# Two score tiles side by side in a linear-attention block: a new order on every engine, and reciprocals spread by DMA

**Profiler page.** How to read it: one execution, slowest core, us unless ns; L and a number is a source line. 1 busy time by engine, 2 the same in 40 slices (tenths; PEclk the granted TensorE clock), 3 DMA queues, 4 the chain that set the end, 5 groups by cost and what they waited for, 6 DMA issues and landing times.

```text
span 179.1 us, 8631 instructions
## 1 busy us (share of the span) xinstructions
PE 165.7 (93%) x3633; PEld 122.9 (69%) x3633; DVE 146.8 (82%) x401; ACT 132.2 (74%) x307; POOL 115.3 (64%) x208
## 2 busy tenths in 40 slices
PE   5788999799999999999999999999999999999980
PEld 4654769475588649875687568864887569757870
DVE  6659998989797988888897889798697869966793
ACT  2669988689688889779877988888977951446610
POOL 6244955462756598649976698659835894657832
PEclk9999999999999999999999999999999999999996
DMA  4894000000000001100020002000010002000121
GB/s 120 217 296 133 4 5 5 0 7 5 0 4 4 4 2 32 33 5 4 0 62 4 4 4 63 1 4 4 10 59 0 4 4 64 4 4 0 59 62 59
DMA packets 8076, 6.06 MB, mean 34 GB/s; under 512 B 347, under 2 KB 7014, under 8 KB 8038
## 3 DMA queue, kind: packets, MB, share of 16 engines
q1 hardware_dynamic: 8016, 5.51, 10.6%
q10 hardware_dynamic: 22, 0.01, 0.0%
HBM read 3.41 MB, written 2.10 MB: 31 GB/s over the span
## 4 chain that ended last, share of the span: by engine, by line
PE 65%; DVE 18%; issue 6%; POOL 5%; ACT 4%; POOLq 0%; DVEq 0%; ACTq 0%
PE bank_a L1266 10%; PE bank_s L1179 9%; PE bank_o L1207 7%; DVE qm L832 5%; PE bank_a L1075 4%; PE bank_a L1252 4%; PE bank_c L1221 4%; PE bank_c L1064 4%; PE bank_o L1201 3%; PE bank_b L1083 3%; PE bank_b L1252 3%; PE bank_a L1124 2%; PE bank_c L1056 2%; PE bank_s L1111 2%; PE bank_c L1230 2%
## 5 line engine op out<-in xcount | busy, mean ns | idle before, releaser
L797 DVE TENSOR_TENSOR sm<-bank_s,causal 128x1024 f32<-128x1024 f32 x32 | 39.0, 1220 | 9.6 <-PE bank_s L1179 9.6
L1266 PE MATMUL bank_a<-w2c,act_h 128*128 128x128 f32 x224 | 27.8, 277 | 0.1
L1266 PEld LDWEIGHTS bank_a<-w2c,act_h 128*128 128x128 f32 x224 | 26.2, 192 | 1.2 <-ACT act_h L634 0.9
L1207 PE MATMUL bank_o<-sm,vtwo 128*32 128x64 f32 x1024 | 24.4, 221 | 0.7 <-issue 0.5
L1179 PE MATMUL bank_s<-qm,kT 32*64 32x128 f32 x1024 | 22.4, 279 | 1.5 <-DVE kT L805 0.7
L1179 PEld LDWEIGHTS bank_s<-qm,kT 32*64 32x64 f32 x1024 | 15.6, 131 | 8.8 <-DVE qm L832 5.7
L444 POOL TENSOR_TENSOR qkcum<-qT,kcum 128x512 f32<-128x512 f32 x8 | 10.2, 1276 | 17.3 <-DVE kcum L813 17.3
L1207 PEld LDWEIGHTS bank_o<-sm,vtwo 128*32 128x32 f32 x1024 | 18.8, 110 | 3.4 <-issue 2.1
L1252 PE MATMUL bank_b<-hT,w1c 128*128 128x512 f32 (+1 forms) x32 | 15.6, 569 | 0.0
L1252 PE MATMUL bank_a<-hT,w1c 128*128 128x512 f32 x28 | 15.6, 637 | 0.0
L620 ACT ACTIVATE z<-t,r_t 128x128 f32<-128x128 f32 x32 | 10.3, 390 | 6.5 <-POOL r_t L410 6.5
(11 more groups left out here) (176 smaller groups left out, 442.0 us busy)
## 6 DMA issues: line engine op xcount, KB each, us to landing
y<-o_sb SPq DMA_DIRECT2D x7, 256.0 KB, 2.3
x_all<-L_attn_x SPq DMA_DIRECT2D x3, 256.0 KB, 3.1
q_sb<-L_ffn_fc_q SPq DMA_DIRECT2D x2, 256.0 KB, 4.5
s_row<-L_ffn_fc_scales SPq DMA_DIRECT2D x2, 256.0 KB, 6.7
y<-o_sb SPq DMA_DIRECT2D x2, 128.0 KB, 1.8
w_raw<-L_attn_Wk SPq DMA_DIRECT2D x1, 64.0 KB, 2.3
w_raw<-L_attn_Wq SPq DMA_DIRECT2D x1, 64.0 KB, 2.2
w_raw<-L_attn_Wv SPq DMA_DIRECT2D x1, 64.0 KB, 2.3
```

Of the source, the lines that this page charges most:

```text
L797: nc.vector.tensor_tensor(sm[c % 2][:].rearrange("p g b q -> p g (b q)"), bank_s[:].rearrange("p (g j) q -> p g (j q)", g=QUADS)[:, :, 0:B ...
L1207: last = nc.tensor.matmul(bank_o[32 * g:32 * g + 32, queries], slot(vtwo[:, G % 2, half, :], i, c, g), sm[c % 2][:, g, 2 * half + i, :], s ...
L1266: last = nc.tensor.matmul(fc2_bank(U, c)[:, tile(c)], act_h[:, i, tile(c)], w2c[:, i, :], start=i == 0, stop=i == FB - 1)
```

**Old kernel.**

| what | before |
|---|---|
| median of three runs | 180.31 us |
| profiled execution, its time / its span | 180.86 us / 179.1 us |
| PE (matmul) busy | 165.7 us, 93% |
| PEld (weight load) busy | 122.9 us, 69% |
| DVE busy | 146.8 us, 82% |
| ACT busy | 132.2 us, 74% |
| POOL busy | 115.3 us, 64% |
| chain that ended last | PE 65%, DVE 18%, issue 6%, POOL 5%, ACT 4% |

**Reference program.**

```python
def block(x):
    a = linear_attention(layernorm(x))        # causal, num / den, then @ Wo.T + bo
    x = x + layernorm(a)
    h = layernorm(x)
    f = ffn(h)                                # h + 0.5 * (silu(ln(h) @ w1 + b1) @ w2 + b2)
    return x + layernorm(f)

def linear_attention(x):                      # for each sequence of 256 and each head
    q, k, v = phi(x @ Wq.T + bq), phi(x @ Wk.T + bk), x @ Wv.T + bv
    num = causal_mask(q @ k.T) @ v            # by chunks, with a state S = sum k v carried on
    den = sum(q * cumsum(k))
    return (num / den) @ Wo.T + bo            # w1: 128 x 512 and w2: 512 x 128, dequantised
```

**Change tried.** Groups 2 to 7 keep the scores of two tiles in `bank_s`, beside each other (`score_columns`), so that two tiles' scores and two tiles' numerators follow one another on TensorE, and the mask of a tile waits for both. The order of the pieces in the loop is new on TensorE, VectorE and ScalarE, and many PSUM banks change hands, with new waits for them. The spreading of the reciprocals leaves TensorE and ScalarE for groups 2 to 7: SyncE sends each head's row eight times to a DRAM buffer with four DMAs, and reads the whole back into `rdT` with one. The diff, cut to its core:

```diff
+        wide = [nc.dram_tensor(f"wide{i}", [TILES, P, P], F32) for i in range(2)]
...
 
 
         def a_bank(U):
-            return bank_c[:] if U <= LAST else score_bank(3)
+            if U > LAST:
+                return score_bank(3)
+            return bank_a[:] if 0 < U < LAST else bank_c[:]
+
+        def z_bank(U):
+            if U > LAST:
+                return score_bank(3)
+            return bank_b[:] if 0 < U < LAST else bank_c[:]
 
         def fc1_bank(U, i):
+            if U < LAST - 1:
+                return (bank_c, bank_b, bank_a, bank_b)[i][:]
             if U < LAST:
-                return bank_a[:] if i % 2 == 0 else bank_b[:]
+                return (bank_a, bank_b)[i % 2][:]
             return score_bank(i) if i < 3 else bank_b[:]
 
         def xT_bank(G):
             return (bank_b, bank_o, bank_b)[G][:] if G < 3 else bank_c[:]
 
+        def q_bank(G):
+            return bank_a[:] if G < 3 else bank_b[:]
+
+        def v_bank(G):
+            return bank_b[:] if G < 3 else bank_a[:]
+
         def ktok_bank(G):
-            return (bank_o, bank_b)[G][:] if G < 2 else bank_a[:]
+            return (bank_o, bank_b, bank_a)[G][:] if G < 3 else bank_b[:]
+
+        def score_columns(G, c):
+
+            start = 0 if G < 2 else (c % 2) * BLOCKS * HP
+            return slice(start, start + BLOCKS * HP)
 
...
         def fc2_bank(U, c=0):
 
             if U <= LAST:
-                return bank_a[:] if U < LAST else a_bank(U)
+                return bank_a[:] if U == LAST - 1 else bank_c[:]
...
-            for U in range(NU):
+
+            def widen_rden(G):
+
+                sp.wait_ge(rden_ready, G + 1)
+                for c in range(TILES):
+                    sp.dma_start(wide[G % 2][c].rearrange("(h e) q -> h e q", e=DH),
+                                 rden[32 * c:32 * c + H, None, :].to_broadcast([H, DH, P])).then_inc(wide_here, 16)
+                sp.wait_ge(wide_here, 64 * (G - 1))
+                once(sp, oT_ready, G - 2)
+                sp.dma_start(rdT[G % 2][:].rearrange("p (c q) -> p c q", q=P),
+                             wide[G % 2][:].rearrange("c p q -> p c q")).then_inc(wide_back, 16)
+
+            def store(U):
                 G = group_of(U)
                 sp.wait_ge(o_ready, U + 1)
                 sp.dma_start(out_d[:, first_tile(U):first_tile(U) + size(U), :], o_sb[G % 2][:, part(U), :]).then_inc(
                     stored[G % 2] if U <= LAST else stored_last, 16)
+
+            for n in range(1, LAST):
+                widen_rden(n + 1)
+                if n >= 2:
+                    store(n - 2)
+            for U in range(LAST - 2, NU):
+                store(U)
...
             for n in range(1, LAST):
-                if n >= 2:
-                    xT_out(n + 1)
-                rdT_out(n)
+                if n == 1:
+                    rdT_out(n)
                 k_out(n + 1)
                 if n == 1:
                     q_out(n + 1)
+                    v_out(n + 1)
+                    normalise_t(n - 1)
+                    hT_out(n - 1)
+                    vtok_out(n + 1)
+                    qm_out(n + 1, 0, 0)
+                    ktok_out(n + 1)
+                    use_silu()
+                    for i in range(FB):
+                        silu(n - 1, i)
+                    normalise_x(n + 2)
+                    xT_out(n + 2)
+                    use_exp()
+                    continue
+                q_out(n + 1)
+                normalise_t(n - 1)
                 v_out(n + 1)
-                normalise_t(n - 1)
-                if n >= 2:
-                    q_out(n + 1)
                 hT_out(n - 1)
                 vtok_out(n + 1)
                 qm_out(n + 1, 0, 0)
-                use_silu()
-                silu(n - 1, 0)
-                silu(n - 1, 1)
-                if n >= 2:
-                    squares_u(n - 2)
-                silu(n - 1, 2)
-                silu(n - 1, 3)
                 ktok_out(n + 1)
                 if n + 1 < LAST:
                     normalise_x(n + 2)
+                use_silu()
+                squares_u(n - 2)
+                silu(n - 1, 0)
+                silu(n - 1, 1)
+                silu(n - 1, 2)
+                if n + 1 < LAST:
+                    xT_out(n + 2)
+                silu(n - 1, 3)
+                if n + 1 < LAST:
                     use_exp()
 
-            rdT_out(LAST)
             normalise_t(LAST - 1)
             squares_u(LAST - 2)
             hT_out(LAST - 1)
 
             def mask_scores(G, c):
                 k = 4 * G + c
-                dve.wait_ge(scores_in_psum, k + 1)
+                dve.wait_ge(scores_in_psum, k + 1 if G < 2 else 4 * G + 2 * (c // 2) + 2)
...
-                                        bank_s[:].rearrange("p (g j) q -> p g (j q)", g=QUADS)[:, :, 0:BLOCKS * HP],
+                                        bank_s[:].rearrange("p (g j) q -> p g (j q)", g=QUADS)[:, :, score_columns(G, c)],
...
             def invert_den(G):
                 dve.wait_ge(den_in_psum, G + 1)
-                once(dve, rdT_in_psum, G - 1)
+                if G == 1 or G == 2:
+                    dve.wait_ge(rdT_in_psum, G)
+                elif G > 2:
+                    dve.wait_ge(wide_here, 64 * (G - 2))
                 nc.vector.reciprocal(rden[:], bank_c[:, 0:P]).then_inc(rden_ready, 1)
...
             def scale_o(U):
                 G = group_of(U)
                 dve.wait_ge(num_in_psum, first_tile(U) + size(U))
-                dve.wait_ge(rdT_ready, G + 1)
+                if G < 2:
+                    dve.wait_ge(rdT_ready, G + 1)
+                else:
+                    dve.wait_ge(wide_back, 16 * (G - 1))
...
-            for n in range(1, LAST):
-                if n >= 2:
-                    mask_scores(n, 1)
-                    first_residual(n - 1)
-                    phi_k(n + 1)
-                    second_residual(n - 2)
-                    mask_scores(n, 2)
-                    cumulate_k(n + 1)
-                else:
-                    mask_scores(n, 2)
-                    phi_k(n + 1)
+            mask_scores(1, 2)
+            phi_k(2)
+            phi_q(2)
+            mask_scores(1, 3)
+            spread_q(2, 1, 0)
+            cumulate_k(2)
+            scale_o(1)
+            mask_scores(2, 0)
+            mask_scores(2, 1)
+            invert_den(2)
+            attention_out(1)
+            state_out(2)
+            stats_a(1)
+            stats_x(4)
+
+            for n in range(2, LAST):
+                first_residual(n - 1)
+                phi_k(n + 1)
+                cumulate_k(n + 1)
+                mask_scores(n, 2)
+                mask_scores(n, 3)
                 phi_q(n + 1)
-                mask_scores(n, 3)
                 spread_q(n + 1, 1, 0)
-                if n == 1:
-                    cumulate_k(n + 1)
-                mask_scores(n + 1, 0)
+                second_residual(n - 2)
                 scale_o(n)
                 invert_den(n + 1)
+                state_out(n + 1)
+                mask_scores(n + 1, 0)
+                attention_out(n)
+                mask_scores(n + 1, 1)
+                stats_a(n)
                 if n + 3 < NG:
                     stats_x(n + 3)
-                attention_out(n)
-                stats_a(n)
-                state_out(n + 1)
-
-            mask_scores(LAST, 1)
+
+            scale_o(LAST)
             first_residual(LAST - 1)
             mask_scores(LAST, 2)
+            mask_scores(LAST, 3)
             second_residual(LAST - 2)
-            scale_o(LAST)
-            mask_scores(LAST, 3)
             scale_o(LAST + 1)
             attention_out(LAST)
...
-                elif G > 2:
-                    pe.wait_ge(a_ready, G - 1)
+                elif G == 3:
+                    pe.wait_ge(rden_ready, 3)
+                    fourth(pe, act_ready, 0, 0)
+                elif G > 3:
+                    fourth(pe, act_ready, G - 3, 0)
...
                 pe.wait_ge(xT_ready, G + 1)
                 if G == 1:
                     pe.wait_ge(k_read, 1)
-                once(pe, a_ready, G - 2)
+                elif G == 2:
+                    pe.wait_ge(a_ready, 1)
...
-                once(pe, u_ready, G - 3)
-                nc.tensor.matmul(bank_a[:], WQ, xnT[:], start=True, stop=True).then_inc(q_in_psum, 1)
+                if G == 3:
+                    pe.wait_ge(state_ready, 3)
+                elif G > 3:
+                    fourth(pe, act_ready, G - 3, 3)
+                nc.tensor.matmul(q_bank(G), WQ, xnT[:], start=True, stop=True).then_inc(q_in_psum, 1)
...
-                if G >= 2:
-                    pe.wait_ge(state_ready, G)
+                elif G == 2:
+                    pe.wait_ge(state_ready, 2)
+                elif G == 3:
+                    pe.wait_ge(a_ready, 2)
+                elif G > 3:
+                    fourth(pe, act_ready, G - 3, 2)
                 for c in range(TILES):
```

(174 more changed lines are left out.)

**Forecast.** TensorE's busy time was taken to bound the kernel's middle; 1.1 us a step, less about 0.1, over five steps gave 5 us, and 2 us came back: 180.3 - 5 + 2 = 177.3 us, range 173.3 to 182.0.

**Outcome.** The kernel now needs 2.0% more time.

The changed kernel takes 184.56 us (median of four runs, 184.23 to 184.76) against 180.62 us (180.27 to 181.46) for the kernel before: it is slower by 3.9 us. The ratio that the repeated runs give is 1.0196, 95% interval 1.0166 to 1.0225; it is not the quotient of the two medians, which is 1.022. So the loss is clear of the noise, but whether it is over 2% is not settled. Its profiled execution took 184.23 us, with a span of 182.4 us against 179.1.

A forecast was written before the change was run, and what follows sets the result against it.

The forecast's parts named there:

- What leaves PE's queue counts, and waits hardly do.: Middle of the kernel: TensorE, busy 18.85 of 19 us, bounds the time, so only work taken off its queue saves time.
- 0.7 us of joins: Loop step: small-piece blocks go from four to two, each costing some 0.34 us in two joins with full matmuls.
- forecast 16.9 and 16.1: Loop step of 18.5 us: VectorE needs 16.9 us and ScalarE 16.1, so most of their work fits, not all.
- The spreading by itself: Loop, from the second turn on: 16 small matmuls spreading the reciprocals leave TensorE, saving 0.40 us a step.
- a whole step of slack: Loop: the spreading of the reciprocals goes to the DMA queues, with one whole step of time to spare.
- the seam: From n = 1 to n = 2: TensorE, VectorE and k's exponentials wait behind normalising x; 2 us lost, last step included.
- The strongest way to the other side: Each loop step: TensorE stops bounding, VectorE and ScalarE expose over 1.5 us of wait; about 183 us; slower by over 1%: 0.16.

**Why the prediction was wrong.**

Forecast was 177.3 us in a range of 173.3 to 182.0, faster by over 1%; measured was 184.56 us, slower by 2%.

The main cause is that TensorE ran out of instructions. The change lines up the numerators and scores of two tiles, so some 300 and 420 records of TensorE's queue (its matmuls, weight loads and waits) follow one another with no full matmul in between, and 256 of them are through in 2.1 to 2.3 us. The next 256 come by one DMA transfer of 16 KB, which is ahead by one block only; TensorE resumed 2.2 to 2.7 us after its start. Six of the twelve pairs of score tiles were stopped in their middle, and stretched by 6.5 us in sum. Four of them (3.8 us) had 256 records ahead of them that went by that fast; at the other two (2.7 us) the transfer had started only 3.6 and 5.6 us after TensorE entered the 256 ahead. With all six off, 184.56 would be an estimated 178.1 us, if no other wait took their place; no run shows that kernel. Moving all instructions by 128 or 32 places moved the stops to other instructions and, each time, onto the borders of blocks of 256; with the runs broken by full matmuls the stops went, and the kernel took 183.40 us (182.15 to 184.27).

- "What leaves PE's queue counts, and waits hardly do." This is the step that failed. It took TensorE to be bound by the durations of its matmuls alone, and put the supply of its instructions at nothing; that took 6.5 us. The kernel before has one such stop of 1.2 us, at about 32 us, on the way to the loop, marked "issue" in its chain of waits; it was there to be read and was passed over.
- A step of the loop was to lose 0.7 us of joins (what the changes between small and full matmuls cost) and 0.4 us of spreading the reciprocals by small matmuls. Right in size: the one loop step with no stop and no wait lasted 18.39 us, where 18.5 was forecast and 19.55 had been, with VectorE busy 16.75 and ScalarE 16.34 us of it (forecast 16.9 and 16.1). Some 0.15 us of the gain is a wait for VectorE's spread q that each step had before.
- The spreading by itself, 0.40 us a step. Too large: that is the duration of its 16 matmuls, and the scores behind them started 0.27 us after them. With the transfers alone in the old order a step went from 19.55 to 19.42 us and the kernel from 181.05 to 179.94, since ScalarE's copy of k and normalising of x stood right behind TensorE and took the other half.
- The DMA transfers that spread the reciprocals instead have a whole step of slack. Right: VectorE never waited for one, and leaving them all out gave 183.81 us, with the stops at the same places.
- 2 us were to be given back at the seam, where the loop goes over from n = 1 to n = 2, and in the last step. Somewhat low: at the seam TensorE waited 0.26 and 0.69 us for x and its copy, and the two steps behind it were 1.47 and 0.81 us longer than the clean one, 0.57 of it being a stop and 0.62 and 0.45 waits for z. That is 2.7 us without stops; the last step was not looked at by itself. By this estimate five steps gave 5 x 1.16 = 5.8 us, and the seam and the stops took 2.7 + 6.5, in sum 3.4 us lost, where the span grew by 3.3.
- The strongest way to the other side was to be VectorE and ScalarE exposing over 1.5 us of wait in each step, 183 us. Its number came near, for another reason, so that is luck. A small part of it is real: with the runs broken and the stops gone, the profiled execution still took 182.15 us, its steps 19.5 to 19.9 us (0.7 us of each are joins given back), with 1.9 us of waits for z in the whole kernel.

Left open is when a block is asked for. Mostly its transfer started within 2 us of TensorE's crossing a border, but in the changed kernel it was once 3.6 us after it (89.00 to 92.58) and once 5.6 us (145.85 to 151.41), and both led to a stop though the 256 instructions had taken 5.0 and 6.7 us. With everything moved by 128 places it once started 1.3 us before the border, and no stop came. No run tells why.

**What to carry to other kernels.**

Small matmuls are cheap in TensorE's time and dear in instructions: before they are put together into longer runs, count the records of the queue and their time, and where 256 go by in under about 3 us, expect a stop. (That is an estimate from the eight traces: of 24 blocks that went by in 1.8 to 2.8 us 20 ended in a stop of 0.4 to 1.7 us, and of 23 that took 3.0 to 3.6 us two did, of 0.3 and 0.6 us. A late transfer stops slower ones too.) A full matmul between them, which costs its joins (0.3 us a block here), also gives the supply time. An "issue" gap between matmuls that have no wait, which moves when instructions are added at the very start, is this; and the medians of two such kernels differed by 1.4 us by the place of the borders, so two orders are compared by their clean steps too. A trace explains the execution that it was taken from: where the executions of a kernel fall into two groups, the other group stays unexplained.

**What the runs showed of the hardware.**

- TensorE's instructions came in 28 or 29 transfers of 16,384 bytes, each 0.88 to 1.69 us long, on a queue of their own. In the eight traces all unexplained stops of over 0.7 us inside or right behind small pieces stood on borders of 256.
- In the first 13 us one-column matmuls with a full 128 x 128 weight cost about as much as wide ones: 34 of their records and 8 of the wide ones took 10.8 us, where 10 wide ones took 4.6. Pieces of 32 x 32 x 32 were cheaper: 64 of their records took 2.2 us at 13.7 us, of which 0.7 was waiting time before.
- Four transfers that each send 16 rows eightfold to DRAM (64 KB) landed in 2.5 us, and the 256 KB back in 2.8.
